# Attention preparation as a written-out pipeline of chunks: bf16 roundings on ScalarE, none on GpSimd, stacks of batch 0 loaded early

## What was changed

The preparation's loops over batches become straight code over eight chunks. GpSimd keeps only the norm's powers and the constants. ScalarE makes the two bf16 roundings of q and of k; VectorE makes the rope products and additions and all the subtractions, in three steps named `take`, `rest` and `low`, and `low` of a chunk comes after `take` of the next. The causal k weights and their rotated copy are one matrix, so that one matmul gives both. TensorE projects the first chunk of a batch, transposes the next batch, then projects the second chunk. The whole values alternate between `work` and `moe_acc`, the transposed h between the halves of `attn_sb`. SyncE waits for the stores of each chunk to land, and loads the stacks of batch 0 right after chunk 1. The file's other hunks rename semaphores and put `wk_both` in place of `wk` and `wk_rot`.

```diff
             def prep_pe(pe):
                 pe.wait_ge(weights_in, 16 * len(w_names))
...
+                def project(i):
+                    b, c = divmod(i, CPB)
+                    pe.wait_ge(ht_ready, i + 1)
+                    if i:
+                        pe.wait_ge(qk_read, i)
+                    rhs = turned(b)[:, c * CH:(c + 1) * CH]
+                    ins = pe.matmul(psum[:, 2, :], wq[:, 0, :], rhs, start=True, stop=True)
+                    if causal:
+                        pe.matmul(psum[:, 3, :], wq[:, 1, :], rhs, start=True, stop=True)
+                        ins = pe.matmul(psum[0:2 * krows, 4, :], wk_both, rhs, start=True, stop=True)
+                    else:
+                        ins = pe.matmul(psum[:, 4, :], wk[:, 0, :], rhs, start=True, stop=True)
+                    ins.then_inc(qk_full, 1)
...
+                turn(0)
+                for b in range(B):
+                    project(CPB * b)
+                    if b + 1 < B:
+                        turn(b + 1)
+                    project(CPB * b + 1)
 
             def prep_dve(dve):
...
-                    link(dve.tensor_copy(hi, work[:, 0, :]))
-                    link(dve.tensor_tensor(work[:, 1, :], work[:, 0, :], hi, ALU.subtract))
-                    link(dve.tensor_copy(mid, work[:, 1, :]))
-                    dve.tensor_tensor(lo, work[:, 1, :], mid, ALU.subtract).then_inc(q_ready, 1)
+
+                def take(i):
...
+                    dve.wait_ge(qk_full, i + 1)
+                    if i >= 2:
+                        dve.wait_ge(parts_ready, i - 1)
                     if causal:
...
+                        dve.wait_ge(qk_read, i + 1)
+                        dve.tensor_tensor(q0, q0, q1, ALU.add)
+                        dve.tensor_tensor(k0, k0, k1, ALU.add).then_inc(whole_ready, 1)
                     else:
...
+                        dve.tensor_scalar(q0, psum[:, 2, :], SCALE, None, ALU.mult)
+                        dve.tensor_copy(k0, psum[:, 4, :]).then_inc(qk_read, 1)
+
+                def rest(i):
+
+                    q0, q1, k0, k1 = whole(i)
+                    dve.wait_ge(high_ready, i + 1)
+                    dve.tensor_tensor(q1, q0, q_part(i, 0), ALU.subtract)
+                    dve.tensor_tensor(k1, k0, k_part(i, 0), ALU.subtract).then_inc(rest_ready, 1)
+
+                def low(i):
+
+                    _, q1, _, k1 = whole(i)
+                    dve.wait_ge(mid_ready, i + 1)
+                    dve.tensor_tensor(q_part(i, 2), q1, q_part(i, 1), ALU.subtract)
+                    dve.tensor_tensor(k_part(i, 2), k1, k_part(i, 1), ALU.subtract).then_inc(parts_ready, 1)
 
                 norm_dve(dve, 0, norm_sm, link, causal)
+                norm_stats(dve, 1, norm_sm, link)
                 dve.wait_ge(weights_in, 16 * len(w_names))
...
+                for i in range(N_CH):
+                    b, c = divmod(i, CPB)
+                    take(i)
+                    if i:
+                        low(i - 1)
+                    if c == 0 and b + 1 < B:
+                        norm_apply(dve, b + 1, norm_sm, causal)
+                    if c == 1 and b + 2 < B:
+                        norm_stats(dve, b + 2, norm_sm, link)
+                    rest(i)
+                low(N_CH - 1)
 
             def prep_act(act):
...
+                turned_out(0)
+                for i in range(N_CH):
+                    b, c = divmod(i, CPB)
+                    q0, q1, k0, k1 = whole(i)
+                    act.wait_ge(whole_ready if causal else qk_read, i + 1)
+                    if i >= 2:
+                        act.wait_ge(q_out, 5 * 16 * (i - 1))
+                        act.wait_ge(k_out, 3 * 16 * (i - 1))
+                    act.activation(q_part(i, 0), q0, ACT.Copy)
+                    act.activation(k_part(i, 0), k0, ACT.Copy).then_inc(high_ready, 1)
...
+                    if c == 0 and b + 1 < B:
+                        turned_out(b + 1)
+                    act.wait_ge(rest_ready, i + 1)
+                    act.activation(q_part(i, 1), q1, ACT.Copy)
+                    act.activation(k_part(i, 1), k1, ACT.Copy).then_inc(mid_ready, 1)
 
             def prep_pool(pool):
...
-                        link(pool.tensor_copy(hi, k0))
-                        link(pool.tensor_tensor(k1, k0, hi, ALU.subtract))
-                        settled(pool)
-                        link(pool.tensor_copy(mid, k1))
-                        pool.tensor_tensor(lo, k1, mid, ALU.subtract).then_inc(kp_ready, 1)
...
             def prep_sp(sp):
...
+                for i in range(N_CH):
+                    sp.wait_ge(parts_ready, i + 1)
+                    for slot, part in enumerate((0, 1, 2, 0, 1)):
+                        sp.dma_start(q_dram[:, slot, :, i * CH:(i + 1) * CH], q_part(i, part)).then_inc(q_out, 16)
+                    for part in range(3):
+                        sp.dma_start(k_dram[0:kv_heads, part, :, i * CH:(i + 1) * CH], k_part(i, part))\
+                          .then_inc(k_out, 16)
+                    sp.wait_ge(q_out, 5 * 16 * (i + 1))
+                    sp.wait_ge(k_out, 3 * 16 * (i + 1))
+                    if i == CPB - 1:
+                        for g in range(GROUPS):
+                            load_stacks(sp, 0, g)
...
             def units_sp(sp):
-                for c in range(CPB):
-                    sp.wait_ge(q_out[c], 5 * 16 * B)
-                    sp.wait_ge(k_out[c], 3 * 16 * B)
-                for g in range(GROUPS):
-                    load_stacks(sp, 0, g)
```

More of the change, by code:

```diff
@@ L299, in attention @@
             n_mdma = 1 if causal else HPG
+            wk_both = wk[:, :, :].rearrange("p a b -> p (a b)")[:, 0:2 * KV_GQA * HD]
             n_set = 2 if causal else 1
             n_rows = 2 if causal else 2 + HEADS
[L302 to L305, removed]
+            (var_ready, stats_ready, h_ready, ht_full, ht_ready, qk_full, v_full, qk_read, v_read, whole_ready, high_ready,
+             rest_ready, mid_ready, parts_ready, q_out, k_out, d_link, p_link, k_ones) = signals(
+                "attn_prep", "var_ready stats_ready h_ready ht_full ht_ready qk_full v_full qk_read v_read whole_ready "
+                "high_ready rest_ready mid_ready parts_ready q_out k_out d_link p_link k_ones")
             norm_sm = (var_ready, stats_ready, h_ready, ht_full, ht_ready)
-            q_out, k_out = (q_out0, q_out1), (k_out0, k_out1)
-            k_bufs = [(work[0:krows, i, :], work[0:krows, j, :]) for i, j in ((3, 4), (5, 2))]
+            N_CH = B * CPB
             (score_full, score_free, m_ready, mt_full, mt_copied, st_full, e_ready, pv_done, o_evac, ot_full,
@@ L320, in attention, with turned, whole, q_part @@
             weights_in, rows_in, later_in = signals("attn_w", "weights rows later_in")
+            def turned(b):
+                return attn_sb[:, (b % 2) * S:(b % 2 + 1) * S]
+            def whole(i):
+                if i % 2:
+                    return moe_acc[:, 0:CH], moe_acc[:, CH:S], work[0:krows, 5, :], work[0:krows, 2, :]
+                return work[:, 0, :], work[:, 1, :], work[0:krows, 3, :], work[0:krows, 4, :]
+            def q_part(i, j):
+                return q_parts[:, i % 2, j, :]
@@ L322, in prep_pe, with k_part, turn @@
+            def k_part(i, j):
+                return k_parts[0:krows, i % 2, j, :]
             def prep_pe(pe):
                 pe.wait_ge(weights_in, 16 * len(w_names))
-                with pe.Fori(0, B) as b:
-                    turn_pe(pe, b, h_ready, ht_full, ht_ready, h_tok)
+                def turn(b):
+                    pe.wait_ge(h_ready, b + 1)
+                    if b:
+                        pe.wait_ge(ht_ready, CPB * b)
                     for c in range(CPB):
[L327 to L336, removed]
@@ L337, in prep_pe @@
                         for i in range(4):
                             k = 4 * c + i
-                            ins = pe.matmul(psum[:, 6, i * krows:(i + 1) * krows], h_t[:, k * P:(k + 1) * P],
-                                            wv[:, 0:krows], start=True, stop=True)
-                        ins.then_inc(qkv_full, 1)
+                            ins = pe.transpose(psum[:, c, i * P:(i + 1) * P], h_tok[:, k * P:(k + 1) * P], ident[:, :])
+                        ins.then_inc(ht_full, 1)
@@ new lines, in project @@
+                def project(i):
[12 more added lines that the diff above has]
+                    if i:
+                        pe.wait_ge(v_read, i)
+                    for j in range(4):
+                        k = 4 * c + j
+                        ins = pe.matmul(psum[:, 6, j * krows:(j + 1) * krows], turned(b)[:, k * P:(k + 1) * P],
+                                        wv[:, 0:krows], start=True, stop=True)
+                    ins.then_inc(v_full, 1)
@@ L343, in prep_dve @@
+                turn(0)
[4 more added lines that the diff above has]
+                    project(CPB * b + 1)
             def prep_dve(dve):
```

(75 more changed lines are left out.)

## The program it belongs to

```python
x = x + 0.5 * _L0_ffn_ref(_layernorm(x), ...)    # causal attention (16 query heads, 4 key heads, rope), then 8 experts
x = x + _L0_attn_ref(_layernorm(x), ...)         # state-space scan
x = x + 0.5 * _L0_ffn_ref(_layernorm(x), ...)    # the same causal attention and experts again
x = x + 0.5 * _L1_ffn_ref(_layernorm(x), ...)    # spectral layer
x = x + _L1_attn_ref(_layernorm(x), ...)         # attention without mask, 16 heads
x = x + 0.5 * _L1_ffn_ref(_layernorm(x), ...)    # spectral layer

# inside an attention:
q, k, v = h @ wq, h @ wk, h @ wv                 # head width 8; causal: q and k turned by rope, h scaled by ln1_w
scores = einsum(q, k) * HD ** -0.5
out = softmax(scores) @ v @ wo
```

## Baseline

| what | value |
|---|---|
| time, median of 3 runs | 3427.98 us (3427.65 to 3429.14) |
| profiled execution, its own time | 3427.97 us |
| profiled execution, its span | 3426.3 us |
| PE busy | 2972.1 us (87%) |
| DVE busy | 2467.6 us (72%) |
| ACT busy | 1689.7 us (49%) |
| POOL busy | 515.0 us (15%) |
| granted TensorE clock, mean | 0.921 |
| preparation of the first attention, first rope product to first row-maximum | 35.4 to 138.9 us |
| preparation of the maskless attention, first q/k copy to first row-maximum | 2494.7 to 2569.1 us |

### Profiler output for the unedited kernel

How to read it: one execution, slowest core, us unless ns; L and a number is a source line. 1 busy time by engine, 2 the same in 40 slices (tenths; PEclk the granted TensorE clock), 3 DMA queues, 4 the chain that set the end, 5 groups by cost and what they waited for, 6 DMA issues and landing times.

```text
span 3426.3 us, 47400 instructions
## 1 busy us (share of the span) xinstructions
PE 2972.1 (87%) x16640; PEld 1313.7 (38%) x16760; DVE 2467.6 (72%) x4819; ACT 1689.7 (49%) x2260; POOL 515.0 (15%) x615
## 2 busy tenths in 40 slices
PE   4699999799994788559999998999749999999995
PEld 1234434366661222213443435666522333333324
DVE  7778888255555999777888854555668888888854
ACT  1066666533323888203666663332112777677772
POOL 4211111100000233250111110000040000000001
PEclk8699999899996899767999998999876999999997
DMA  3301110000000000122110100000051111111001
GB/s 88 108 19 27 28 27 10 1 1 0 0 1 10 0 1 1 36 70 73 27 25 21 27 1 1 0 0 0 7 146 39 33 33 29 24 31 33 19 6 29
DMA packets 63366, 88.43 MB, mean 26 GB/s; under 512 B 10968, under 2 KB 38232, under 8 KB 62424
## 3 DMA queue, kind: packets, MB, share of 16 engines
q1 hardware_dynamic: 63176, 85.92, 10.3%
HBM read 59.94 MB, written 22.54 MB: 24 GB/s over the span
## 4 chain that ended last, share of the span: by engine, by line
PE 44%; DVE 5%; issue 5%; POOL 3%; ACT 2%; SPq 1%; DMA 0%; DVEq 0%; POOLq 0%; ACTq 0%
PE psum L484 11%; PE psum L607 11%; PE psum L587 9%; PE psum L784 6%; PE psum L773 3%; DVE m_max L506 2%; ACT e_t L698 2%; PE psum L615 1%; DVE q_stack L1306 1%; PE psum L269 1%; PE psum L955 1%; PE psum L481 0%; POOL work L420 0%; POOL small L250 0%; DMA k_stack<-k_dram 0%
## 5 line engine op out<-in xcount | busy, mean ns | idle before, releaser
L506 DVE TENSOR_REDUCE m_max<-psum 128x4 f32<-128x512 f32 (+4 forms) x2304 | 1390.8, 655 | 302.9 <-PE psum L484 290.5
L698 ACT ACTIVATE e_t<-psum 128x1024 f32<-128x1024 f32 (+3 forms) x1280 | 1076.7, 893 | 541.5 <-PE psum L587 537.8
L484 PE MATMUL psum<-k_stack,q_stack 96*128 96x512 bf16 (+3 forms) x3328 | 822.2, 323 | 64.3 <-DMA k_stack<-k_dram 46.4
L587 PE MATMUL psum<-q_stack,k_stack 120*128 120x512 bf16 (+4 forms) x2560 | 660.5, 349 | 5.9 <-ACT e_t L698 4.3
L607 PE MATMUL psum<-e_t,v_all 128*9 128x512 f32 (+3 forms) x5120 | 589.3, 532 | 13.2 <-POOL e_t L721 11.2
L484 PEld LDWEIGHTS psum<-k_stack,q_stack 96*128 96x128 bf16 x3328 | 270.2, 99 | 654.4 <-DVE m_max L506 409.8
L784 PE MATMUL psum<-h_t,k_stack 128*128 128x512 f32 x1024 | 465.4, 598 | 8.2 <-DVE e_t L872 8.2
L913 ACT ACTIVATE e_t<-psum 128x512 f32<-128x512 f32 x256 | 152.0, 597 | 496.9 <-PE psum L784 496.8
L872 DVE TENSOR_TENSOR e_t<-e_t,psum 128x512 f32<-128x512 f32 x256 | 175.4, 688 | 288.4 <-ACT e_t L913 286.8
L587 PEld LDWEIGHTS psum<-q_stack,k_stack 97*128 97x128 bf16 (+1 forms) x2560 | 231.5, 98 | 227.3 <-ACT e_t L698 49.3
L721 POOL TENSOR_SCALAR_AFFINE_SELECT e_t<-e_t 128x512 f32<-128x512 f32 x256 | 163.1, 637 | 884.9 <-ACT e_t L698 884.9
(11 more groups left out here) (161 smaller groups left out, 2314.5 us busy)
## 6 DMA issues: line engine op xcount, KB each, us to landing
q_stack<-q_dram SPq DMA_DIRECT2D x144, 192.0 KB
q_dram<-q_parts SPq DMA_DIRECT2D x120, 128.0 KB, 2.3
k_stack<-k_dram SPq DMA_DIRECT2D x48, 192.0 KB
k_stack<-k_dram SPq DMA_DIRECT2D x96, 48.0 KB
k_stack<-in_w SPq DMA_DIRECT2D x2, 2048.0 KB, 14.3
k_dram<-k_parts SPq DMA_DIRECT2D x24, 128.0 KB
q_stack<-m_t SPq DMA_DIRECT2D x64, 48.0 KB
q_stack<-in_zero_rows SPq DMA_DIRECT2D x3, 768.0 KB
```

Of the source, the lines that this page charges most:

```text
L484: ins = pe.matmul(psum[:, bank, o0:o0 + w], q_stack[0:SROWS, head, qt * P:(qt + 1) * P], k_stack[0:SROWS, k_head, k0:k0 + w], start=not di ...
L506: dve.tensor_reduce(dst, src, AX.X, ALU.max).then_inc(score_free, 1)
L587: ins = pe.matmul(psum[:, 3 + 2 * p + j, off:CH], k_stack[0:rows, k_head, kt * P:(kt + 1) * P], q_stack[0:rows, head, q0:(h + 1) * CH], st ...
L698: act.activation(e_t[:, k % 2, 2 * p:2 * p + 2, off:CH], psum[:, 3 + 2 * p:5 + 2 * p, off:CH], ACT.Exp).then_inc(e_ready, 1)
```

## A guess before measuring

VectorE was taken to bound the middle of each preparation, 23.5 us a causal batch. 11 us less in each causal attention, 22 in both, and 8 more in the maskless one gave 14 less: 3414 us, range 3400 to 3431.

## Measured

The edit saved 0.97% of the run time.

| | before | after |
|---|---|---|
| time, median of 4 runs | 3427.82 us (3427.02 to 3429.14) | 3394.85 us (3393.52 to 3395.91) |
| span of the profiled execution | 3426.3 us | 3391.8 us |
| POOL busy | 515.0 us | 389.3 us |
| ACT busy | 1689.7 us | 1732.8 us |
| DVE busy | 2467.6 us | 2418.9 us |

The ratio is 0.9903, 95% interval 0.9886 to 0.9920: 33 us faster, where 14 was forecast and 3400 was the lower bound. Five marks in the two timelines tell in which block the time went; a block begins where its first weight load is issued.

What follows compares the result with a forecast made beforehand.

Steps and rivals of the forecast that it cites:

- the start: First causal preparation: the first `take` no longer waits for the v matmuls, minus 1.5 us.
- three batches: Causal preparation: a batch costs 24.5 to 26 us instead of 23.5, plus 5 us in three batches.
- the wait at the end: Causal preparation: with early stacks the first row-maximum follows the last `low` within about a microsecond, minus 14.5 us.
- The maskless preparation: Maskless attention: stores behind 4.7 MB of loads hold ScalarE's rounding, the backlog isn't caught up, 8 us more.
- VectorE's work: Causal batches: VectorE loses four casts a batch and gains the k work, about 3 us less.
- idle time: Causal batches: second chunk's projection stands behind the next batch's transposes, some 7 us; VectorE fills only 1.4 with `rest`.
- the 77 to 90 that were forecast: Maskless preparation: time from the first `take` to the end after the last `low`, 77 to 90 us against 74.
- The strongest way to the other side: Stores behind loads in causal attentions too, 10 us each; low-clock projections take their gain; 15 more in the maskless: 3437 us.

## Afterwards

### Why the prediction was wrong

The direction and the main cause were right; the size was not: 14 us less was forecast, 33 was measured. In the first causal preparation the start gained 2.9 us (1.5 forecast), three batches gained 2.1 (a loss of 5 forecast), and the wait at the end gained 14.7 (14.5 forecast). The maskless preparation lost 6.3 (8 forecast).

**The main cause.** Before, all engines waited 15.3 us at the end of a causal preparation for the last stores to land and for batch 0's loads. Loading batch 0 right after chunk 1, the second of the eight pieces of 512 tokens, took this to 0.6 us. The kernel before with the early loads alone takes 3402.1 us against 3428.7, so they are worth 26.6 us; the changed kernel with only the loads put back takes 3425.3, so the rewritten pipeline is worth about 3 without them (at the edge of the noise: ratio 0.9981 to 1.0000) and 7 with them. The prediction's 14.5 us for this wait was right.

**The step that failed.** The prediction said that a batch of a causal preparation "costs 24.5 to 26 us instead of 23.5, plus 5 in three batches". Measured, the three batches take 22.9, 24.1 and 21.5 us, together 2.1 less than before: 7 us off in the first causal attention, and the second gains as much as the first. The sum had two terms, VectorE's work and its idle time, and both were mis-sized:

- VectorE's work was put at 3 us less per batch, counted from the four casts taken away and the k operations added. It fell by 5.1, 3.7 and 4.1, together 12.9 instead of 9. The count left out that GpSimd's k work also stretched VectorE's other operations. The largest share is in the normalised tiles, which the change doesn't touch: VectorE made the 16 tiles of a batch in 4.9, 7.4 and 7.4 us before, and makes them in 4.1 us now, 7.4 us less in three batches. With the early loads alone in the kernel before, the tiles stay as slow (544 and 445 ns instead of 540 and 440), so the loads are not what sped them up; with all roundings on VectorE and GpSimd silent they stay at 328. VectorE's groups before (35 to 106 us), with busy us and mean ns of one; x24 counts the tiles of three batches:

```profile
L235 DVE TENSOR_SCALAR z_sb<-x_sb,mv,small x24 | 13.0, 540 | 0.6 <-POOL small L260 0.6
L237 DVE TENSOR_SCALAR h_tok<-x_sb,mv,small 128x128 f32 x24 | 10.6, 440 | 0.0
L370 DVE TENSOR_TENSOR work<-work,q_parts 128x512 f32<-128x512 f32 x6 | 5.5, 922 | 0.2
```

After:

```profile
L237 DVE TENSOR_SCALAR h_tok<-x_sb,mv,small 128x128 f32<-128x128 f32 x24 | 7.9, 328 | 0.0
L235 DVE TENSOR_SCALAR z_sb<-x_sb,mv,small 128x128 f32<-128x128 f32 x24 | 7.9, 328 | 0.0
L406 DVE TENSOR_TENSOR work<-work,q_parts 128x512 f32<-128x512 f32 x3 | 2.0, 679 | 2.6 <-ACT k_parts L447 2.6
```

Most of VectorE's subtractions took 1.0 us before and take 0.67 to 0.69 now. A rounding on VectorE takes 0.43 us when GpSimd has none of this work, and 1.3 beside it; the kernel before shows both:

```profile
62.22 0.43 DVE L369 CAST q_parts<-work 128x512 bf16<-128x512 f32 x1
...
74.93 1.64 POOL L416 TENSOR_TENSOR work<-work 32x512 f32<-32x512 f32 x1 [4.98 <-DVE work L359]
75.48 1.38 DVE L369 CAST q_parts<-work 128x512 bf16<-128x512 f32 x1
```

The Trainium skill, "SBUF — State Buffer", section "Who interferes with whom", says that VectorE's casts and scalar operations from SBUF can contend with GpSimd for a pair of ports, and its operations with two inputs there contend with GpSimd's reads, under an exclusive lock, the loser waiting for the whole operation. The trace agrees: an operation of 0.33 us took 3.62 beside a memset of 3.51.

- VectorE's idle time rose from 4.2 to 15.0 us in the three batches, by 10.8, where the forecast sum implies 14. From the next batch's transposes to the end of the projections was put at about 7 us, from 8.5 with four matmuls. It took 5.9 (40.52 to about 46.4 us, and about the same in the two batches behind it). VectorE idled 4.9, 4.7 and 2.0 us for it, and another 2.6 us in the third batch for a rounding held up by stores. That wait for the projection is real: with both chunks projected before the transposes the kernel takes 3379.2 us, 15.6 less.

**The start of a preparation.** Minus 1.5 us was forecast for not waiting for the v matmuls. The first rope product came 2.9 earlier, mainly since GpSimd's memset of 3.5 us no longer held up VectorE's normalised tiles. With the memsets put back ahead of the second batch's norm that product comes 2.7 us later again, so 0.2 is left for the reason that the prediction gave. The kernel then takes 3403.7 us, 8.9 more, 2.4 and 3.5 of it in the two causal blocks and 2.3 in the maskless preparation. The prediction has no term for GpSimd's memsets.

**The maskless attention.** Plus 8 us was forecast, because the stores of chunk 2 stand behind the loads and ScalarE may not round chunk 4 before they land; plus 6.3 was measured, with VectorE idle for 24.0 us at that place. From the first q and k taken to the last parts ready it was 81.7 us, in the 77 to 90 that were forecast, though the second chunk was stored after 22.5 us instead of 27. With a quarter of the loads early and the others after the last chunk the kernel takes 3373.0 us, 21.8 less than the changed one, so this was the cause. The Trainium skill, "DMA: Bandwidth & Descriptors", section "Queues, rings and completion order", says that each DMA engine takes a ring's descriptors in order; that agrees with stores issued from 2489.4 us on that had landed only at 2508.7, where a chunk's stores alone take about 7 us.

**The strongest way to the other side** was 3437 us, with the same delay of stores in the causal attentions. In the first of them VectorE waited only 2.6 and 2.2 us for roundings held up by stores, and with the loads late VectorE reached the end of the preparation just 1.0 us earlier. A likely reason, not tested by itself, is that chunks come every 10 to 12 us there and that the 12 loads of k move 48 KB each instead of 192. The other part of that way, projections at the lower clock, was there too: after TensorE had idled for 7.2 us or more, the two q projections behind the transposes took 1.9 and 1.3 to 1.5 us, at a granted clock of 0.63 to 0.65 from transposes to projections, where those of the next chunk took 1.1 and 1.0 at 1.00. But that stretch, low clock included, took only the 5.9 us above.

**What stays open.** Of the 20.6 us of the two causal stretches, 1.0 and 0.4 came after the first row-maximum; where is not known. Putting the roundings on VectorE, GpSimd silent, costs 10.2 us; how much a k split on GpSimd alone would cost in the new order was not tried, nor what the joint k matmul, the straight code and the queue's wait for each landing are worth by themselves. What the roundings on ScalarE (10.2) and the later memsets (8.9) gain, against what the late second projection costs (15.6), would explain why the pipeline as a whole is worth so little, but the three were measured one at a time and need not add up.

### What to carry to other kernels

Where a phase ends with a store to DRAM and a load back of its first part, that first part can be loaded as soon as it is complete; this was worth 27 of the 33 us here. But loads put in front of double-buffered stores on one queue hold the producers two chunks later: load early only what the next phase needs first, which was worth another 22 us. The order on TensorE counts too: transposes for the next batch, put in front of a projection that VectorE waits for, cost 15.6 us here. And when work leaves GpSimd, count its neighbours' stretched operations on VectorE, not only the operations moved.

### What the runs showed of the hardware

A GpSimd memset of one partition (1x4096 bf16) took 3.51 us and held a VectorE operation of 0.33 us for 3.62 us; begun while VectorE was idle, it stretched none of the operations that VectorE started beside it. The issue of a DMA on SyncE's queue is not a fixed cost: loads of batch 0 took 0.37 us each in the first attention, up to 1.1 us each at the end of the maskless one's 24, and the five q stores right behind those 6.48 us, where the five q stores of the other chunks took 3.1 to 3.3. VectorE's rope products, which read one input from PSUM, kept their steps of 0.6 to 0.7 us from 32.5 us on, the same as in the next chunk, while the same memset ran on GpSimd (31.84 to 35.35 us in the changed kernel).
